# A recurrent layer solved by guess passes: one pass of 14 moves from an eight-step linear sum, with LayerNorm on POOL and the FFN spread into the last pass

## The edit

- The two guess passes (19 moves) become one of 14 moves, from step 4 of the chunk on. Its start is a linear sum over the eight steps before, made in four hops of two steps, in which a constant factor of 0.72 a step stands for the norm.
- In the polar iterations ScalarE makes all copies of the iterates and of their transposes, and TensorE takes transpose and Gram product in turn for each matrix; the first Gram product is made of the unscaled matrix and scaled afterwards.
- All rows of LayerNorm are normalised on POOL, the last batches during the hops and the guess moves; the order of the batches changes, and the angles are reduced partly on POOL.
- 13 of the 16 FFN pieces run in the last pass, in place of the fill products; PSUM banks and the places of the value products change with it. DIAG of the pass end moves from POOL to VectorE, and the copies M, OL and O2T from ScalarE to VectorE.

```diff
-FIRST = 25
-GUESS_PASSES = 2
+START = 4
+TERMS = 8
+DECAY = 0.72
+START_WEIGHT = 0.36
...
-    MOVES = [(j, p) for p in range(GUESS_PASSES + 1) for j in range(0 if p else FIRST + 1, STEPS, 2)]
+    MOVES = [(j, p) for p in range(2) for j in range(0 if p else START, STEPS, 2)]
...
+    HOPS = [j % STEPS for j in range(START - TERMS, START, 2)]
+    OWN = START // 2
+    ORDER = (7, 0, 1, 2, 3, 4, 5, 6)
...
-    PAIRS_A = {0: (1, 2, 3), 1: (5, 6), 2: (8, 9)}
-    PAIRS_B = {0: (4,), 1: (7,), 2: (10,), 3: (11,), 4: (12,), 5: (13,), 6: (14,), 7: (15,)}
-    FFN_A = {m: m - 3 for m in range(3, 3 + STEPS // 2)}
-    V_A = {10: 2, 11: 4, 12: 6, 13: 8, 14: 10}
-    V_B = {8: 0, 9: 1, 10: 3, 11: 5, 12: 7, 13: 9, 14: 11, 15: 12, 16: 13, 17: 14, 18: 15}
-    assert GUESSES == 19
+    PAIRS_A = {0: (2, 3), 2: (4, 5), 4: (6, 7), 6: (8, 9), 9: (10, 11), 10: (12, 13), 12: (14, 15)}
+    TILES_A = {1: 4, 3: 5, 5: 6, 8: 7}
+    FFN_A = {7: 0, 8: 1, 11: 2, **{m: m - 11 for m in range(GUESSES, GUESSES + 13)}}
+    V_A = {1: (0,), 3: (3,), 7: (7,), 13: (13, 14, 15)}
+    V_B = {1: 1, 2: 2, 4: 4, 5: 5, 6: 6, 8: 8, 9: 9, 10: 10, 11: 11, 12: 12}
+    V_COPIED = {1: (0,), 3: (1,), 5: (2,), 7: (3,), 9: (4,), 11: (5,), 13: (6, 7)}
+    SD_AT = {2: 6, 5: 7}
+    assert GUESSES == 14
...
                 pool.tensor_tensor(PV[:, j % 4, :], VT[:, tile(j)], wt[:, :], ALU.mult).then_inc(S["pv_done"], 1)
+                if j % 2 and m - 2 in FFN_A:
+                    ffn_added(FFN_A[m - 2])
+                if j % 2 and m in FFN_A:
+                    ffn_sum(FFN_A[m])
...
             for it in range(POLAR_ITERS):
-                if 0 < it < POLAR_ITERS - 1:
-                    act.wait_ge(S["px_transposed"], it * 2)
-                    act.copy(PXT[it % 2][1][:, :], NEXTT[1][:, 0:P]).then_inc(pxt_copied[1], 1)
...
+                if it:
+                    for m in range(2):
+                        act.wait_ge(S["px_transposed"], it * 2 - 1 + m)
+                        act.copy(PXT[it % 2][m][:, :], NEXTT[m][:, 0:P]).then_inc(pxt_copied[m], 1)
...
+            act.wait_ge(S["turn_d"], 1)
+            act.activation(CS[:, :], ANG[:, :, :].rearrange("p a c -> p (a c)"),
+                           ACT.Sin).then_inc(S["cs_done"], 1)
             act.activation(ROOT_OF_ONE[:, 1:2], ONES[:, 0:1], ACT.Sqrt)
-            act.wait_ge(S["ol_done"], 1)
-            act.copy(OL[:, :], NEXT[0][:, 0:P]).then_inc(S["ol_copied"], 1)
...
+            act.wait_ge(S["ntd_copied"], 1)
+            act.copy(MNT[:, 1, :], GRAM[1][:, 0:P]).then_inc(S["nt_copied"], 1)
+            for i in range(2, 4):
+                xt_copied(i)
+            deviations(5)
...
+            for h in range(len(HOPS) - 1):
+                dve.wait_ge(S["hop_done"], h + 1)
...
+                    dve.tensor_scalar(SUM[h % 2][:, :], HB[h % 2][:, 0:P], DECAY * DECAY, None,
+                                      ALU.mult).then_inc(S["hop_copied"], 1)
...
+            def rows_prepared(m):
+                if m in (0, 3):
+                    row_rstd(5 + m // 3)
+                    row_stats(6 + m // 3, front)
...
             for m in range(GUESSES):
                 j = MOVES[m][0]
+                rows_prepared(m)
+                if ends_pass(m + 1):
+                    end_prepared(m)
                 mid(m, j)
                 mid_norm(m)
                 second(m, j)
-                if ends_pass(m + 1):
-                    end_prepared(m)
                 end(m, j)
                 transposed(m + 1)
...
             def fill(n):
 
+                pe.wait_ge(S["ffn_sq"], STEPS // 2)
                 for _ in range(n):
                     pe.matmul(FILL[:, 0:P], ONES16[:, :], ONES16[:, :], start=True, stop=True)
...
+            def hop(h):
+                t = HOPS[h]
...
+                pe.matmul(HB[h % 2][:, 0:P], MNT[:, 0, :], XNT[:, tile(t + 1)], start=True, stop=False)
...
+                last = pe.matmul(HB[h % 2][:, 0:P], MNTD[:, :], XNT[:, tile(t)], start=False, stop=h == 0)
+                if h:
+                    pe.wait_ge(S["o2_copied"], 1)
+                    pe.wait_ge(S["hop_copied"], h)
+                    last = pe.matmul(HB[h % 2][:, 0:P], O2T[:, :], summed(h), start=False, stop=True)
+                last.then_inc(S["hop_done"], 1)
...
-            transposed(0)
+            hop(0)
+            transpose_tiles(2)
+            hop(1)
             pair(0)
+            hop(2)
+            transpose_tiles(3)
+            hop(3)
...
+                    if m in FFN_A:
+                        ffn(FFN_A[m])
+                    else:
+                        fill(3)
                 transposed(m + 1)
-                for i in PAIRS_B.get(m, ()):
-                    pair(i)
                 if m in V_B:
                     values(V_B[m])
                 if m >= GUESSES:
                     projected(j)
-                    fill(4)
+                    if m not in FFN_A:
+                        fill(4)
```

More of the change, by code:

```diff
@@ L43, in bass_layer @@
     STORES = (4, 8, 12, 16, 20, 24, 28, 30, 32)
-    assert P == 128 and B * NCHUNK == P and FIRST % 2 == 1
+    assert P == 128 and B * NCHUNK == P and START % 2 == 0
     E = P + 1
@@ L109, in bass_layer @@
         EDGE = [sb(f"EDGE{i}", [P, B, NCHUNK]) for i in range(2)]
+        HOPE = sb("HOPE", [P, B, NCHUNK])
+        SUM = [sb(f"SUM{i}", [P, P]) for i in range(2)]
         DIAG = sb("DIAG", [P, P])
@@ L197, in bass_layer @@
         GRAM, NEXT, NEXTT, PRE = bank[0:2], bank[2:4], bank[4:6], bank[6:8]
-        YB, PB, TB, FILL = bank[0:4]
-        FB, PJ = bank[4:6], bank[6:8]
-        OUT_BANKS, TM = bank[4:7], bank[7]
+        YB, PB, TB = bank[0:3]
+        FB, FILL, PJ = bank[5], bank[5], bank[6:8]
+        HB, XB = bank[4:6], [*bank[6:8], bank[6], *([bank[3]] * 5)]
+        VB = [*([bank[4]] * 7), bank[3]]
+        TM, SHIFT_OUT = bank[3][:, 0:P], bank[5][:, P:P + 1]
+        OUT_BANKS = [bank[i][:, 0:P] for i in (4, 6, 7)]
         def split(ap):
@@ L231, in _ @@
             sp.dma_start(WP[0][:, :], W_lh).then_inc(S["wp_loaded"], 16)
-            for b in range(BATCHES):
+            for b in ORDER:
                 sp.dma_start(X[:, b * BT:(b + 1) * BT, :], x_view[:, b * BT:(b + 1) * BT, :]).then_inc(x_loaded[b], 16)
-                if b == 1:
+                if b == 0:
                     for src, dst in ((Wv, WV), (Wc, WC), (Wq, WQ)):
@@ L276, in _, with rows_normalised @@
             pool.dma_start(H0[:, :], identity.rearrange("(c a) -> c a", a=1)).then_inc(S["h0_loaded"], 16)
-            for b in range(BATCHES):
-                pool.wait_ge(S["rstd_done"], b + 1)
-                for t in (b * BT, b * BT + 3):
+            pool.wait_ge(S["ang_loaded"], 4 * 16)
+            pool.tensor_tensor(ANG[:, :, :], ANG[:, :, :], NOISE[:, :, :], ALU.add).then_inc(S["ang_sum"], 1)
+            pool.wait_ge(S["ang_sum"], 1)
+            pool.tensor_scalar(ANG[:, 0, :], ANG[:, 0, :], math.pi / 2, None, ALU.add).then_inc(S["ang_sum"], 1)
+            pool.wait_ge(S["ang_sum"], 2)
+            pool.tensor_scalar(TURN[:, :, :], ANG[:, :, :], 0.5 / math.pi, ROUND, ALU.mult,
+                               ALU.add).then_inc(S["turn_a"], 1)
+            pool.wait_ge(S["turn_a"], 1)
+            pool.tensor_scalar(TURN[:, :, :], TURN[:, :, :], ROUND, None, ALU.subtract).then_inc(S["turn_b"], 1)
+            def rows_normalised(i):
+                pool.wait_ge(S["rstd_done"], i + 1)
+                for t in range(ORDER[i] * BT, (ORDER[i] + 1) * BT):
                     pool.tensor_scalar(XN[:, t, :], X[:, t, :], MV[:, t, 0:1], RSTD[:, t:t + 1],
[L282 to L287, removed]
+                                       ALU.subtract, ALU.mult).then_inc(S["xn_done"], 1)
             def ffn_sum(f):
@@ L299, in ffn_added @@
                                    ALU.add).then_inc(S["xf_done"], 1)
[L301 to L308, removed]
+            for i in range(BATCHES - 1):
+                rows_normalised(i)
+            for m in range(GUESSES):
+                if m - 2 in FFN_A:
+                    ffn_added(FFN_A[m - 2])
+                if m in FFN_A:
+                    ffn_sum(FFN_A[m])
+                if m == 6:
+                    rows_normalised(BATCHES - 1)
             pool.wait_ge(wt_ready, GUESSES + 1)
@@ L341, in _, with deviations, xt_copied @@
             act.activation(NRM[:, :], PRE[0][:, 0:2], ACT.Sqrt).then_inc(S["polar_nrm"], 1)
[L343 to L352, removed]
-            for it in range(POLAR_ITERS):
-                if 0 < it < POLAR_ITERS - 1:
-                    act.wait_ge(S["px_transposed"], it * 2)
-                    act.copy(PXT[it % 2][1][:, :], NEXTT[1][:, 0:P]).then_inc(pxt_copied[1], 1)
-                if it < POLAR_ITERS - 1:
-                    rows_normalised(it - LN_ITER - 3, 2)
+            act.wait_ge(S["wp_transposed"], 1)
+            for m in range(2):
+                act.copy(PXT[0][m][:, :], PRE[1][:, m * P:(m + 1) * P]).then_inc(pxt_copied[m], 1)
```

(186 more changed lines are left out.)

226 lines of the change are left out of this document (85 added, 141 removed).

## What the kernel has to compute

```python
def polar_orthogonal(W, iters=12):
    X = W / (jnp.linalg.norm(W) + 1e-08)
    X, _ = jax.lax.scan(lambda X, _: (1.5 * X - 0.5 * (X @ X.T @ X), None), X, None, length=iters)
    return X

def attn(x, Wq, Wv, Wc, identity, W_lh, W_rh):          # x: (8, 512, 128)
    O_lh, O_rh = polar_orthogonal(W_lh), polar_orthogonal(W_rh)
    q, v = x @ Wq.T, x @ Wv.T
    def step(h, q_t):
        h_new = rms(h @ O_lh.T + q_t @ O_rh.T)          # rms(z) = z / sqrt(mean(z*z) + 1e-6)
        return h_new, h_new
    _, qs = jax.lax.scan(step, broadcast(identity), swapaxes(q, 0, 1))
    return (swapaxes(qs, 0, 1) * v) @ Wc.T

def ffn(x, theta, phi, theta_noise, phi_noise):
    real = x @ jnp.cos(theta + theta_noise)
    imag = x @ jnp.sin(phi + phi_noise)
    return jnp.sqrt(real * real + imag * imag)

xn = layernorm(x)
out = x + attn(xn, ...) + ffn(xn, ...)
```

## Where the time went without the edit

| what | value |
|---|---|
| time, median of 3 | 160.6 us (159.28 to 161.03) |
| the profiled execution: its time, its span | 159.56 us, 157.7 us |
| busy: PE, DVE, ACT, POOL | 121.5, 94.3, 83.9, 56.2 us |
| chain that ended last, by engine | PE 50%, DVE 25%, ACT 11%, issue 7%, POOL 3% |
| mean granted clock of TensorE | 0.927 |
| POOL, mean of one: FS (L293), XF (L298), PV (L324), XN (L281) | 733, 754, 453, 847 ns |

### Its profile

One profiled execution on the slowest core, in us unless ns is written; L12 is line 12 of the kernel. 1 busy time (PEld: TensorE's weight loads), 2 busy tenths in 40 slices (PEclk: granted clock), 3 DMA queues, 4 the chain that ended last, 5 costly groups with the idle time before them and its releaser, 6 DMA issues.

```text
span 157.7 us, 2766 instructions
## 1 busy us (share of the span) xinstructions
PE 121.5 (77%) x767; PEld 96.5 (61%) x767; DVE 94.3 (60%) x410; ACT 83.9 (53%) x307; POOL 56.2 (36%) x94
## 2 busy tenths in 40 slices
PE   6888888846977988789998885399986886886730
PEld 6766776735766666456575544377775675765510
DVE  3499999723432545546555463255578788788740
ACT  3146999975444567667776656233334434444300
POOL 7106778400010133646455465422133233323300
PEclk9999999999997899999999999755599999999975
DMA  5970000000000000000000000000110110110210
GB/s 131 292 261 0 0 6 0 0 0 4 0 2 0 0 0 0 4 0 0 0 2 2 2 0 0 4 0 10 56 63 4 69 71 2 67 67 4 91 44 10
DMA packets 3347, 5.00 MB, mean 32 GB/s; under 512 B 448, under 2 KB 1344, under 8 KB 3328
## 3 DMA queue, kind: packets, MB, share of 16 engines
q1 hardware_dynamic: 3024, 4.46, 8.5%
q0 software_dynamic: 160, 0.26, 0.5%
q10 hardware_dynamic: 144, 0.07, 0.1%
HBM read 2.69 MB, written 2.10 MB: 30 GB/s over the span
## 4 chain that ended last, share of the span: by engine, by line
PE 50%; DVE 25%; ACT 11%; issue 7%; POOL 3%; DVEq 1%; ACTq 0%; POOLq 0%
PE bank L896 8%; DVE W L664 7%; PE bank L904 7%; PE bank L853 6%; PE bank L768 4%; PE bank L863 3%; DVE WMID L647 3%; PE bank L812 3%; DVE SQM L652 3%; PE bank L905 3%; PE bank L798 3%; PE bank L885 2%; DVE bank L658 2%; DVE WTM L671 2%; PE bank L763 2%
## 5 line engine op out<-in xcount | busy, mean ns | idle before, releaser
L853 PE MATMUL bank<-IDENT,W 128*128 128x128 f32 x33 | 11.3, 343 | 14.3 <-DVE W L664 13.8
L293 POOL TENSOR_TENSOR FS<-FSQ 128x256 f32<-128x256 f32 x16 | 11.7, 733 | 28.5 <-ACT FSQ L429 28.5
L647 DVE SCALAR_TENSOR_TENSOR WMID<-UZ,RT,bank 128x129 f32<-128x129 f32 x33 | 11.6, 350 | 16.5 <-PE bank L904 14.4
L410 ACT ACTIVATE SQE<-W 128x129 f32<-128x129 f32 x35 | 10.9, 312 | 18.5 <-DVE W L664 18.5
L853 PEld LDWEIGHTS bank<-IDENT,W 128*128 128x128 f32 x33 | 4.8, 144 | 23.3 <-DVE W L664 23.3
L896 PE MATMUL bank<-WCT,PV 128*128 128x128 f32 x64 | 16.3, 342 | 2.8 <-POOL PV L324 2.8
L768 PE MATMUL bank<-ONES 128*128 128x128 bf16 x157 | 17.9, 237 | 0.0
L281 POOL TENSOR_SCALAR XN<-X,MV,RSTD 128x128 f32<-128x128 f32 x16 | 13.5, 847 | 11.8 <-DVE RSTD L569 11.8
L875 PE MATMUL bank<-CS,XNT 128*128 128x256 f32 x64 | 17.3, 396 | 0.0
L633 DVE COPY WT<-bank 128x128 f32<-128x128 f32 x33 | 9.6, 291 | 12.5 <-PE bank L853 12.5
L446 ACT ACTIVATE SQM<-WMID 128x129 f32<-128x129 f32 x16 | 5.0, 314 | 21.9 <-DVE WMID L647 21.9
(11 more groups left out here) (151 smaller groups left out, 275.6 us busy)
## 6 DMA issues: line engine op xcount, KB each, us to landing
X<-in_L_attn_x_dram SPq DMA_DIRECT2D x8, 256.0 KB, 5.5
out_dram<-OUT SPq DMA_DIRECT2D x7, 256.0 KB, 2.0
out_dram<-OUT SPq DMA_DIRECT2D x2, 128.0 KB, 1.7
WP<-in_L_attn_W_rh_dram ACTq DMA_DIRECT2D x1, 64.0 KB, 1.9
WP<-in_L_attn_W_lh_dram SPq DMA_DIRECT2D x1, 64.0 KB, 2.3
ANG<-in_L_ffn_theta_dram POOLq DMA_DIRECT2D x1, 64.0 KB, 3.8
WV<-in_L_attn_Wv_dram SPq DMA_DIRECT2D x1, 64.0 KB, 3.7
ANG<-in_L_ffn_phi_dram POOLq DMA_DIRECT2D x1, 64.0 KB, 3.6
```

The lines of the kernel that those rows point to most:

```text
L293: pool.tensor_tensor(FS[:, f % 2, :, :], FSQ[:, f % 2, :, 0:P], FSQ[:, f % 2, :, P:2 * P], ALU.add).then_inc(S["ffn_sum"], 1)
L647: dve.scalar_tensor_tensor(out=WMID[:, 0:E], in0=UZ[:, uz(j), 0:E], scalar=norm_of(m), in1=YB[:, 0:E], op0=ALU.mult, op1=ALU.add).then_inc ...
L853: pe.transpose(TB[:, 0:P], state(s)[:, 0:P], IDENT[:, :]).then_inc(t_done, 1)
```

## Expected

It took the kernel as latency-bound by one repeating chain through TensorE, VectorE and ScalarE. 160.6 - 18.5 (guesses) - 2 (ahead of them) - 3 (last pass) = 137.1 us; it predicted 137 us, 8 in 10 between 131 and 145.

## Measured

Run time went down by 16.2%.

The changed kernel takes 133.55 us in the median of 10 runs (133.15 to 135.29); the kernel before took 159.33 us in the same comparison (10 runs). The ratio is 0.838, with a 95% interval of 0.835 to 0.841. The profiled execution took 133.8 us and has a span of 132.0 us.

What follows compares the result with a forecast made beforehand.

Steps and rivals of the forecast that it cites:

- The guess moves: Guess stage: 14 moves at 2.85 us plus 1.7 us make 41.6 us in place of 60.1 us, so 18.5 us go.
- the extra for the pass end and for longer moves: Guess stage: 1.7 us on top of the 14 moves, for the pass end and the moves that carry two pairs.
- LayerNorm statistics ride free in VectorE's gaps: Guess moves: LayerNorm statistics now ride in them, and VectorE has idle gaps there; no size of its own given.
- Ahead of the guesses: Everything before the guess moves: table loads, polar steps and hops together give a net 2 us less.
- The polar iterations: Polar steps: less LayerNorm work on ScalarE and one Gram less at the start save an estimated 2.5 to 3 us.
- one Gram less would help at the start: Start of the polar steps: one Gram fewer, counted within the estimated saving of 2.5 to 3 us.
- the term for the hops: Before the guesses: four hops, each a product, a copy and the next product, add about 1 us each.
- 3 us of table loads: Ahead of the guesses: VectorE copies the left factor, so two table loads and the Sin leave the chain, about 3 us.
- The last pass: Final pass: 3.0 us a move, 13 of 16 moves carrying an FFN piece; the pass gets 3 us shorter.
- The cause that the prediction named: Start of the final pass: TensorE waited 2.31 us for POOL, still finishing the FFN, with granted clock 0.62 over 15.1 us.
- The strongest way to slower: Single guess pass misses the tolerance: fifteen more passes of 32 steps, over 800 us; chance of slower 0.03.

## Afterwards

### Why the prediction was right, and where it was wrong

The prediction was 137 us with a range of 131 to 145 us; 133.55 us was measured, against 159.33 us for the kernel before (ratio 0.838, 0.835 to 0.841). The main cause is the smaller count of guess moves: 14 in place of 19 cut the guess stage from 60.2 to 41.2 us, 19.0 of the 25.7 us by which the span fell. The second is the last pass, which fell from 51.1 to 44.5 us; the backlog of FFN work behind which it no longer begins accounts for 5.0 of these 6.5 us by one trace. That the total came so close is in part luck, as errors of opposite sign stand in it: the stages ahead of the guesses gave 1.7 us less than forecast and the last pass 3.55 us more.

**The guess moves, held.** The prediction said that one chain through TensorE, VectorE and ScalarE sets a move, and took 41.6 us for 14 moves; they took 41.18 us. Ten of them took 2.75 to 2.81 us. Putting a whole pass of 16 moves back added 51.5 us to the guess stage: 44.8 us by 2.77 us a move and 0.44 us for its pass end, and 6.7 us because the granted clock fell to half level, at which fourteen moves took 0.45 us and the pass end 0.41 us more. More fill products in that pass did not bring the clock back, so the added pass at full clock was not measured as a whole. Five moves are worth 5 x 2.77 = 13.9 us by this price. Most of the rest is in the first three moves, which took 4.52, 3.75 and 5.55 us before and 2.80, 2.77 and 3.49 us after, a difference of 4.8 us; that is read from the two traces only. Inside the 41.2 us two errors partly cancel: a move is 0.08 us cheaper than the 2.85 us it was priced at, and the extra for the pass end and for longer moves is 2.4 us and not 1.7 us. The step that LayerNorm statistics ride free in VectorE's gaps failed in two moves, which took 3.49 and 3.42 us: there VectorE stood waiting for ScalarE's root of the row variances, which comes behind ScalarE's copies, before it could make the sum that the next move starts from. Together that is 1.4 us.

```profile
45.07 0.18 DVE L577 RECIPROCAL RSTD<-SD 128x4 f32<-128x4 f32 x1 [0.93 <-ACT SD L370]
```

**Ahead of the guesses, the sizes were wrong.** The prediction expected 2 us; the first sum of a guess came only 0.3 us earlier. The polar iterations gave what was expected, 23.8 to 20.7 us. But the step that one Gram less would help at the start failed: the first polar product began at 7.02 us instead of 6.36 us, since the Gram product of the raw matrix and four filler products now stood in TensorE's queue ahead of it. With the Gram behind the norm and the filler out, it began at 5.90 us; the two were not taken apart, and that kernel took 133.4 us, no measured gain, as the granted clock fell at the start of the last pass in its trace. And the term for the hops was too low: four hops at 1 us each in place of 3 us of table loads make 1 us more, but from the last polar product to the first sum it took 8.64 us, against 6.64 us before, 2.0 us more. The loads did leave the chain, but in their place 3.2 us of products and copies pass before the first hop's sum is copied (27.84 to 31.01 us), the next three hops take 3.8 us (to 34.82 us), 1.27 us each with row transposes and a pair's products between them, and another 1.66 us pass before the first sum, with a pair's products ahead of the state's in the queue.

**The last pass, mis-sized.** The prediction took 3.0 us for a move with an FFN piece and a gain of 3 us; these moves took 2.87 us, as the moves with filler did before, and the gain was 6.55 us, of which 6.3 us lie in the first four moves. The cause that the prediction named is shown for the wait: in the kernel before, with the FFN two moves earlier and nothing else of the change, the 2.31 us wait for POOL was gone and the last pass fell from 51.1 to 46.1 us in one trace. The whole kernel gained less, about 2.7 us (ratio 0.983, 0.975 to 0.991). The backlog is not the only cause of the fall of the clock: without it the clock still fell at the pass end, for some 7 us in place of 14 us. What removed the remaining 1.5 us was not tested by itself.

**Where the FFN stands matters more than the prediction said.** It set no price on leaving FFN pieces in the shorter guess stage. With ten pieces back in the guess moves the kernel took 138.11 us, ratio to the kernel before 0.869 (0.863 to 0.875), and the guess moves grew by 4.3 us: FFN products and pairs stood ahead of the state's transpose, the last LayerNorm rows stood behind FFN additions on POOL, and POOL's additions slowed VectorE's norm from 0.29 us to as much as 0.82 us. So with 14 moves the count and the spread belong together. The changed kernel itself, with three pieces left in its guess moves, pays 0.53 us in one move:

```profile
63.15 0.73 POOL L308 TENSOR_TENSOR FS<-FSQ 128x256 f32<-128x256 f32 x1 [2.57 <-ACT FSQ L458]
63.20 0.82 DVE L688 CUSTOM_DVE_ANT_0 SQM<-WMID 128x129 f32<-128x129 f32 x1
```

The Trainium skill, "SBUF — State Buffer", section "Who interferes with whom", says that a VectorE instruction with two inputs in SBUF contends with a GpSimd instruction that reads SBUF, and that the order of issue decides which of the two is blocked. The trace of the changed kernel agrees: where POOL's addition of 0.73 us started 0.05 us ahead of the norm, the norm took 0.82 us and ended 0.14 us after it. Whether the norm was held for the whole of the addition is not shown, since it takes 0.29 us by itself.

The strongest way to slower, further passes after a missed tolerance, did not come about: none runs in the trace. Whether one pass would also do without the eight-step sum was not tried.

### What to carry to other kernels

When one latency chain repeats, price the change by the number of its turns times the length of one, and take the length from a turn at full clock that carries no other work. Work that rides in the gaps is free only where it ends before the chain's next instruction on its engine: look at each queue for what stands ahead of the chain, and at the start of a stage for work left over from the last. And reckon what replaces a wait before you book its removal as a gain.

### What the runs showed of the hardware

With a whole guess pass put back into the changed kernel, the clock fell to half level in the first moves of that pass, after TensorE had been idle for 1.44 us, and stayed there through the pass, with four fill products a move (0.53) and with twelve (0.52); it rose only after the last pass, with its FFN products, had begun. Half level cost 0.45 us of a 2.77 us move and not double, since only the transpose and the state product on TensorE stretch (waits of 0.42 and 0.68 us became 0.57 and 0.99 us). The changed kernel with its first Gram products behind the norm and without the filler, which brings the first guess move forward by 0.9 us, gave that gain in two runs (132.60 and 132.73 us, mean clock 0.987 and 0.983) and none in two others (134.07 us, 0.962 and 0.961).
